# Counting edges with one-hots: four of sixteen made by ScalarE in two passes, sixteen slot addresses loaded at a time

## The diff under test

Chunks are counted in groups of sixteen. VectorE makes the source one-hots of the first twelve, in a ring of 12. ScalarE makes the other four: a first pass for each of them writes |number - source| (Abs with the negated source as bias) into one of two buffers (`far`), and one second pass over all four writes relu(1 - that) into a single buffer of four one-hots (`apart`), after TensorE has finished the group before. VectorE first writes the negated sources (`back`). TensorE loads sixteen addresses at a time instead of eight.

```diff
-    RING = 16
+    SPAN, ON_SCALAR = 16, 4
+    BY_VECTOR = SPAN - ON_SCALAR
+    RING = 12
     LEAD = 8
-    AHEAD = 8
...
+                v.tensor_scalar(back, src[:, :], -1.0, None, ALU.mult).then_inc(turned, 1)
+                made = 0
                 for w in range(windows):
                     for c in range(NCB):
                         n = w * NCB + c
                         if w == 0:
-                            v.tensor_scalar(lane_hot[c], m.counting[:, 0:P], lane[:, c:c + 1], None, ALU.is_equal)
-                        wait_at_least(v, counted, n + 1 - RING)
-                        v.tensor_scalar(ring[:, n % RING, :], m.counting[:, w * WINDOW:(w + 1) * WINDOW], src[:, c:c + 1],
-                                        None, ALU.is_equal).then_inc(hot, 1)
+                            last = v.tensor_scalar(lane_hot[c], m.counting[:, 0:P], lane[:, c:c + 1], None, ALU.is_equal)
+                        if n % SPAN < BY_VECTOR:
+                            if made >= RING:
+                                old = made - RING
+                                v.wait_ge(counted, old // BY_VECTOR * SPAN + old % BY_VECTOR + 1)
+                            last = v.tensor_scalar(ring[:, made % RING, :], m.counting[:, w * WINDOW:(w + 1) * WINDOW],
+                                                   src[:, c:c + 1], None, ALU.is_equal)
+                            made += 1
+                        if w == 0 or n % SPAN < BY_VECTOR:
+                            last.then_inc(hot, 1)
...
             @block.scalar
             def _(a):
-                for w in range(windows):
-                    leave(a, lambda dst, bank: a.activation(dst, bank, ACT.Copy), w, range(ON_ACT), left_a)
+                def part(q):
+                    for f in range(ON_SCALAR):
+                        w, c = divmod(q * SPAN + BY_VECTOR + f, NCB)
+                        last = a.activation(far[q % 2][:, f * WINDOW:(f + 1) * WINDOW], m.counting[:, w * WINDOW:(w + 1) * WINDOW],
+                                            ACT.Abs, bias=back[:, c:c + 1])
+                    last.then_inc(parted, 1)
+
+                def close(q):
+                    a.wait_ge(parted, q + 1)
+                    wait_at_least(a, counted, q * SPAN)
+                    a.activation(apart, far[q % 2], ACT.Relu, scale=-1.0, bias=m.ones[:, 0:1]).then_inc(near, 1)
+
+                groups = windows * NCB // SPAN
+                a.wait_ge(turned, 1)
+                part(0)
+                for q in range(groups):
+                    if q + 1 < groups:
+                        wait_at_least(a, near, q)
+                        part(q + 1)
+                    if q % (NCB // SPAN) == 0 and q:
+                        leave(a, lambda dst, bank: a.activation(dst, bank, ACT.Copy), q // (NCB // SPAN) - 1, range(ON_ACT), left_a)
+                    close(q)
+                leave(a, lambda dst, bank: a.activation(dst, bank, ACT.Copy), windows - 1, range(ON_ACT), left_a)
...
                     for c in range(NCB):
                         n = w * NCB + c
-                        if c % AHEAD == 0:
-                            at = offsets(nc, mybir.EngineType.PE, m.slotC, c, AHEAD, (T - 1) * WINDOW)
-                        pe.wait_ge(hot, n + 1)
-                        pe.matmul(slots[:, bass.ds(at[c % AHEAD], WINDOW)], lane_hot[c], ring[:, n % RING, :],
+                        if c % SPAN == 0:
+                            at = offsets(nc, mybir.EngineType.PE, m.slotC, c, SPAN, (T - 1) * WINDOW)
+                        if n % SPAN < BY_VECTOR:
+                            hots += 1
+                            pe.wait_ge(hot, hots)
+                            columns = ring[:, made % RING, :]
+                            made += 1
+                        else:
+                            if w == 0:
+                                hots += 1
+                                pe.wait_ge(hot, hots)
+                            pe.wait_ge(near, n // SPAN + 1)
+                            f = n % SPAN - BY_VECTOR
+                            columns = apart[:, f * WINDOW:(f + 1) * WINDOW]
+                        pe.matmul(slots[:, bass.ds(at[c % SPAN], WINDOW)], lane_hot[c], columns,
                                   start=False, stop=False).then_inc(counted, 1)
```

More of the change, by code:

```diff
@@ L731, in count_edges @@
         sem = lambda n: semaphore(m, nc, f"count_{n}")
-        ring = m.hT[:, :, :, :].rearrange("p b k n -> p (b k n)").bitcast(F16)[:, 0:RING * WINDOW]\
-            .rearrange("p (u n) -> p u n", u=RING)
+        flat = m.hT[:, :, :, :].rearrange("p b k n -> p (b k n)").bitcast(F16)
+        ring = flat[:, 0:RING * WINDOW].rearrange("p (u n) -> p u n", u=RING)
+        apart = flat[:, RING * WINDOW:(RING + ON_SCALAR) * WINDOW]
+        rest = m.h[:, 1, :].bitcast(F16)[:, 0:ON_SCALAR * WINDOW]
+        back = m.h[:, 0, T * (NP // WINDOW):T * (NP // WINDOW) + NCB]
+        far = [rest, m.ra[:, :, :].rearrange("p c f -> p (c f)")[:, 0:ON_SCALAR * WINDOW // 2].bitcast(F16)]
         homes = [m.own[:, :].bitcast(F16), m.rows[:, :, :].rearrange("p g d -> p (g d)").bitcast(F16),
@@ L739, in count_edges @@
             sem(n) for n in ("hot", "counted", "closed", "left_a", "left_v", "summed"))
+        turned, parted, near = sem("turned"), sem("parted"), sem("near")
         slots = m.ps[:, 0:BANKS, :].rearrange("p a n -> p (a n)")
@@ L781, in _ @@
             def _(a):
-                for w in range(windows):
-                    leave(a, lambda dst, bank: a.activation(dst, bank, ACT.Copy), w, range(ON_ACT), left_a)
+                def part(q):
[19 more added lines that the diff above has]
+                leave(a, lambda dst, bank: a.activation(dst, bank, ACT.Copy), windows - 1, range(ON_ACT), left_a)
             @block.tensor
             def _(pe):
+                made = hots = 0
                 for w in range(windows):
```

## The computation

```python
src = jnp.concatenate([_s, _d, _loop])
dst = jnp.concatenate([_d, _s, _loop])
...
den = jax.ops.segment_sum(ex, row, num_segments=N_NODES)
att = ex / den[row]
agg = jax.ops.segment_sum(att[:, None] * h[col], row, num_segments=N_NODES)
...
neigh = jax.ops.segment_sum(feature[src], dst, num_segments=n)
degs = jax.ops.segment_sum(jnp.ones_like(dst, dtype=feature.dtype), dst, num_segments=n)
```

## The kernel as it stood

| | |
|---|---|
| time, median of 3 runs | 2899.83 us (2897.82 to 2902.0) |
| the profiled execution | 2899.43 us, span 2897.5 us |
| first and last start of the windows' one-hots (L768) | 271.6 and 492.9 us from the span's start |
| in the stretch 268 to 500 us: one-hots of sources, L768 | 880, VectorE busy 188.4 us |
| one-hots of lanes, L766 | 176 in three homes, busy 19.7, 15.7 and 7.9 us |
| matmuls of counts, L797 | 880, in three forms, busy 70.5, 58.1 and 28.0 us |
| copies out by ScalarE, L783 | 15, busy 7.9 us |
| granted TensorE clock, 271.6 to 324, to 368, to 412, to 456, to 497 us | 0.58, 0.72, 1.00, 1.00, 1.00 of full speed |

### Profiler output for the unedited kernel

The page is one execution under the profiler, slowest core; times in us unless marked ns, Lnnn a source line. Parts: engine busy times, 40 slices in busy tenths (PEclk is TensorE's granted clock), DMA queues, the critical chain, the costliest instruction groups (busy, mean ns, idle before and its releaser), DMA issues. The chain is left out here.

```text
span 2897.5 us, 32807 instructions
## 1 busy us (share of the span) xinstructions
PE 2284.2 (79%) x7191; PEld 1065.0 (37%) x7192; DVE 2128.9 (73%) x4420; ACT 1303.4 (45%) x3505; POOL 1310.2 (45%) x1262
## 2 busy tenths in 40 slices
PE   1257866598999899788798896899389974599988
PEld 1212344354444344333233342333233323344445
DVE  6899999844666511499567699555589987899976
ACT  0000000415888510244655443665166644588854
POOL 0000000714777672493677710777077740377710
PEclk9999599699999999999899998999699985699999
DMA  2000000403000140233878433877212213367720
GB/s 104 16 0 1 1 1 26 134 2 102 3 3 3 36 132 2 57 124 117 283 207 261 110 128 146 275 211 208 21 38 46 46 36 145 116 206 208 204 50 29
DMA packets 128565, 278.00 MB, mean 96 GB/s; under 512 B 33761, under 2 KB 36598, under 8 KB 128442
## 3 DMA queue, kind: packets, MB, share of 16 engines
q0 software_dynamic: 62480, 150.74, 19.9%
q1 hardware_dynamic: 65962, 125.83, 12.4%
HBM read 208.77 MB, written 67.34 MB: 95 GB/s over the span
## 5 line engine op out<-in xcount | busy, mean ns | idle before, releaser
L1450 POOL DMA_INDIRECT rows<-rel_table,ix_src x352 | 344.4, 978 | 287.6 <-POOLq L1877 178.1
L1517 PE MATMUL ps<-rows,stage 128*128 128x512 f32 x704 | 350.6, 620 | 91.1 <-DMA rows<-rel_table,ix_src 79.5
L1499 DVE TENSOR_TENSOR region<-region,ps 128x512 f32 x352 | 241.7, 687 | 136.4 <-PE ps L1517 107.5
L157 POOL DMA_INDIRECT recA<-rec_blk,pos_blk x170 | 300.2, 1766 | 72.8 <-issue 42.5
L1353 POOL DMA_INDIRECT rows<-xt_table,ib x208 | 200.5, 964 | 206.7 <-ACT ib L1321 142.2
L1977 PE MATMUL ps<-region,own 128*128 128x512 f32 x640 | 285.7, 606 | 0.0
L152 POOL COPY pos_blk<-posA 125x5 uint32 (+1 forms) x34 | 9.2, 272 | 592.4 <-POOLq L751 496.0
L1842 PE MATMUL ps<-region,rows 128*128 128x512 f32 x640 | 276.3, 592 | 0.0
L157 POOL DMA_INDIRECT recC<-rec_blk,pos_blk x170 | 227.2, 1337 | 72.4 <-issue 41.4
L1226 DVE TENSOR_REDUCE rows<-ps 128x8 f32<-128x1024 f32 x208 | 242.0, 1217 | 23.4 <-PE ps L1279 19.8
L1330 ACT ACTIVATE stage<-rows,region 128x64 f32<-128x64 f32 x832 | 220.3, 336 | 45.6 <-DMA rows<-xt_table,ib 34.3
(11 more groups left out here) (325 smaller groups left out, 4254.0 us busy)
## 6 DMA issues: line engine op xcount, KB each, us to landing
rel_table<-region SPq DMA_DIRECT2D x20, 1024.0 KB, 4.5
rel_table<-rows SPq DMA_DIRECT2D x20, 1024.0 KB, 4.2
xt_table<-stage SPq DMA_DIRECT2D x40, 256.0 KB, 2.0
region<-xt_table SPq DMA_DIRECT2D x10, 1024.0 KB, 13.7
region<-in_w SPq DMA_DIRECT2D x9, 1024.0 KB, 22.7
region<-in_spline_wT SPq DMA_DIRECT2D x8, 1024.0 KB, 5.3
region<-in_basis SPq DMA_DIRECT2D x8, 1024.0 KB, 15.7
count_table<-region SPq DMA_DIRECT2D x10, 640.0 KB, 3.3
```

The lines of the kernel that those rows point to most:

```text
L157: pool.indirect_dma_start(out=self.table, out_offset=bass.IndirectOffsetOnAxis(ap=m.pos_blk[:, u, j:j + 1], axis=0), in_=m.rec_blk[:, u, j ...
L1450: pool.indirect_dma_start(out=m.rows[:, c % G, :], out_offset=None, in_=table, in_offset=bass.IndirectOffsetOnAxis(ap=index[:, c:c + 1], a ...
L1499: v.tensor_tensor(acc, acc, m.ps[:, 2 * s, :], op=ALU.add).then_inc(added, 1)
L1517: pe.matmul(m.ps[:, 2 * s, :], onehot[:, c % HOT, :], m.rows[:, g, :], start=True, stop=True).then_inc(summed, 1)
```

## Forecast, written ahead of the run

VectorE was taken to bound window 0, VectorE and TensorE almost level windows 1 to 4. Savings of 9 and 22 us, less 4, gave 27 us and 2873 us, 8 times in 10 between 2860 and 2890.

## Measured

Faster: a run takes 0.6% less time than it did.

The changed kernel takes 2882.0 us in the median (2877.91 to 2886.48, 4 runs), against 2899.28 us for the kernel before beside it (2897.82 to 2902.0, 4 runs): 17.3 us less, ratio 0.994 with a 95% interval of 0.9922 to 0.9957. The prediction was 2873 us, between 2860 and 2890.

A forecast was written before the change was run, and what follows sets the result against it.

The forecast's parts named there:

- Window 0: First counting window, bound by VectorE: four fewer one-hots a group save 0.8 us on each of 11 groups, 9 us.
- both halves are needed: Windows 1 to 4: TensorE and VectorE both take 3.18 us per sixteen chunks, so relieving VectorE alone would give little.
- TensorE's address gap: Windows 1 to 4: idle time while slot addresses load, mostly fixed, 0.67 us for eight, estimated 0.85 us for sixteen.
- the two as level: Windows 1 to 4 before the change: VectorE and TensorE run almost level, each 3.18 us for sixteen chunks.
- 4 us off: Counting stage: deduction from the gain for ScalarE's speed, window boundaries and TensorE's lower clock early in window 1.
- ScalarE's pace: Counting stage: four first passes, one second pass and two hand-overs take 2.6 to 2.9 us a group, close to TensorE's.
- the two hand-overs: ScalarE's one-hot loop in the counting stage: two hand-overs a group, 0.1 us each.
- slope of 0.58 ns an element: ScalarE's passes: cost per element from 336 ns for 64 and 597 ns for 512 elements.
- The way to a loss: Windows 1 to 4 lose 14 us through a growing gap and ScalarE at 3.5 us: about 2905 us; slower 0.06.
- Passing on to the end: After the counting stage: nothing later depends on it but its end, so all 27 us reach the total.

## Looking back

### Why the prediction was right in its direction and too large in its size

**The cause of what was measured.** The change takes a quarter of the source one-hots off VectorE. In window 0 VectorE, which makes a second one-hot for each chunk there, is busy without a break, and the window fell from 63.3 to 55.0 us: 8.3 of the stage's 18.2 us. In the other four windows VectorE and TensorE were both nearly full, TensorE with the idle time in which slot addresses are loaded into its registers, so neither half of the change does much alone. After the change TensorE sets their pace: sixteen chunks take 1.86 us of weight loads and 1.18 us of address load, 3.05 us in place of 3.18. In windows 2 to 4 the means are:

| | windows 2 to 4, each | total, ratio to the kernel before |
|---|---|---|
| kernel before | 39.1 us | 1 |
| only the addresses sixteen at a time | 39.0 us | 0.9999 (0.999 to 1.0009) |
| only ScalarE's share of the one-hots | 38.3 us | 0.9965 (0.9954 to 0.9977) |
| both, the change | 37.1 us | 0.994 (0.9922 to 0.9957) |
| both halves, but the addresses four at a time | 41.5 us | a single execution, 2895.65 against 2895.87 us |
| both halves, and the addresses loaded once a window (wrong counts) | 32.7 us | 0.9886 (0.9866 to 0.9906) |

The intervals of the change and of ScalarE's share alone overlap a little; that loading sixteen addresses in place of eight adds something is read from the windows, 38.3 against 37.1 us.

**Window 0: 9 us forecast, 8.3 measured.** Four of sixteen one-hots of 0.199 us leave VectorE's queue, 0.8 us a group of sixteen chunks. The sum came close, and the kernels with ScalarE's share all close this window at 325.7 to 327.5 us, those without it at 334.3 and 334.9 us.

**That both halves are needed in the later windows: right.** The prediction said that relieving VectorE alone would give little there; it gave 0.8 us a window of 39.1. That the other half alone gives next to nothing, which "both halves are needed" implies, the runs show too: 0.1 us a window.

**TensorE's address gap: the step that failed, the size of one term.** Between two bursts of matmuls TensorE stands idle while the next slot addresses go to its registers. The prediction took this gap as mostly fixed, because the waits at another loop that loads four addresses came to 0.57 us each, close to the 0.67 us for eight, and put sixteen at 0.85 us. It is 1.18 us. A group of sixteen chunks takes 1.86 + 1.18 = 3.05 us instead of 1.84 + 0.85 = 2.69 us, and so a group gains 0.13 us over 3.18 and not 0.49: 44 groups give 6 us and not 22. With four addresses at a time in this very loop the gap was 0.41 us, with eight 0.67 us. The number at the other loop was a mean over 18 of its 52 rounds, those whose idle time the profile put down to issue, in a loop that also waits for other engines (ScalarE's copies ended 17.4 us of the idle time there, 32 times) and that ran at a granted clock of 0.50, where the later windows of this stage have 1.00. It was no measure of the load alone; which of the two made the difference is open. The Trainium skill, "DMA: Bandwidth & Descriptors", section "Latency and other measured facts", gives `tensor_load` a floor of about 600 ns. No run here shows how long an address load lasts, only the idle time that it leaves: with four addresses that was 0.41 us, in a round of 0.86 us. So the idle time, which is what a window pays, can be shorter than such a floor, and the rest of a load may hide under the matmuls before it.

**What made up for part of it.** Windows 1 to 4 gained 9.6 us, more than 44 times 0.13 = 5.7. In windows 2 to 4 the gain is 2.0 us each. Of these, with VectorE relieved, 1.2 us come with the loads of sixteen in place of eight; the idle time of TensorE's weight loads in one such window sums to 14.2 us with eight and 12.8 us with sixteen. The other 0.8 us are VectorE's: beside its one-hots it copies banks out and sums counts, was busy 38.7 of 39.1 us in a window, and so was the longer of the two by that much; the prediction had taken the two as level. Window 1 gained 3.6 us, 1.6 us more than the others, and this goes with the clock: from 330 to 340 us the granted clock was 1.00 of full speed, 2.4 GHz, while in the kernel before it was 0.50, 1.2 GHz, from 336 to 344 us. The four kernels agree: at a mean granted clock of 0.84 and 0.83 in window 1 (the kernel before, and with only the addresses sixteen at a time) the window is 2.6 and 2.1 us longer than the later ones, at 0.97 and 0.96 (the change, and with only ScalarE's share) 1.1 us. No run changed the clock alone. The prediction took 4 us off for ScalarE's pace, the boundaries and this clock; instead, window 1's clock and VectorE's 0.8 us a window brought some 4 to 5 us. Windows 1 to 4 were forecast to gain 22 - 4 = 18 us and gained 9.6; that the total stayed within the stated range owes to the range's width and to these unforeseen gains, not to the term for the gap.

**ScalarE's pace: within the forecast, with its pieces off.** Forecast 2.6 to 2.9 us a group, it is 2.85 us busy in the change and 2.78 us where ScalarE alone sets the pace. That this fell inside is in part luck, as the errors of the pieces partly cancel: a first pass takes 0.496 us, (1.70 - 0.496) / 3 = 0.40 us apart, against 0.38 estimated, and the second pass 1.148 us against 0.90; the two hand-overs, forecast at 0.1 us each, cost next to nothing. The prediction's slope of 0.58 ns an element was too low: (1148 - 496) / 768 = 0.85 ns here. It was drawn between two unlike instructions, a copy of 512 elements out of PSUM and a scaled one of 64 that also reads a second operand. The Trainium skill, "ScalarE: Activation LUTs", section "What ACT_TABLE_LOAD costs", gives 0.833 ns an element and about 280 ns on top for an activation whose bias is an operand with one value a partition, which makes an estimated 493 and 1133 ns for 256 and 1024 elements; the trace agrees, with 496 and 1148 ns.

**The way to a loss**, a gap that grows with the addresses and a ScalarE that needs 3.5 us a group and holds TensorE up, was half true: the gap does grow, but less than in proportion (0.67 us for eight, 1.18 for sixteen), and ScalarE needs 2.85 us. A group still became 0.13 us shorter.

**Passing on to the end.** The prediction let the whole gain pass to the total. In the medians it nearly did: 18.2 us at the stage's end by the profiles, 17.3 us in the total. In the one profiled execution of the changed kernel only 12.7 us were left at the end, and with the addresses loaded once a window 27.8 of 34.5 us; why is open.

### What to carry to other kernels

Where two engines are level, relieving one measures as little or nothing, and the same change counts once the other is relieved too: test the halves together before one is thrown away. Loading addresses into an engine's registers is work that the busy times don't show; it is read from the idle time of the weight loads marked "issue", and sized at two batch sizes in the same loop, since most of it may go by the address (here 0.064 us each and 0.15 us a batch) and not by the batch.

### What the runs showed of the hardware that wasn't expected

TensorE stood idle 0.41, 0.67 and 1.18 us while 4, 8 and 16 addresses went to its registers, between bursts of matmuls whose operands were ready. But early in window 1 of the kernel before, where the granted clock was 0.50 up to 344.5 us and 1.00 from 345 us and TensorE had fallen behind VectorE, 39 weight loads went by without such a gap:

```profile
341.05 6.17 PEld L797 LDWEIGHTS ps<-hT,own 128*128 128x128 f16 x39 [0.28 <-issue]
```

Four address loads of eight fall within them. So an address load isn't always paid for; that it then runs beside matmuls still queued is likely, and not shown.

The granted clock differed in window 0: mean 0.57 in the kernel before (271.6 to 334.9 us) and 0.71 in the changed one (271.6 to 326.3 us), 0.68 with eight addresses a load, and 0.58 with the addresses loaded once, where TensorE's matmuls were busy 53.0 of 54.1 us by the modelled ends. In this window VectorE sets the pace, so the clock cost nothing until the next one began. What made the difference was not tried.
